# A selective-scan block with a mixture of experts: scan results move from PSUM to SBUF, and two PSUM banks change their use

**Profile.** One profiled execution on the slowest core, in us unless ns is written; L12 is line 12 of the kernel. 1 busy time (PEld: TensorE's weight loads), 2 busy tenths in 40 slices (PEclk: granted clock), 3 DMA queues, 4 the chain that ended last, 5 costly groups with the idle time before them and its releaser, 6 DMA issues.

```text
span 298.8 us, 3167 instructions
## 1 busy us (share of the span) xinstructions
PE 253.6 (85%) x900; PEld 145.2 (49%) x900; DVE 245.9 (82%) x329; ACT 204.7 (69%) x340; POOL 223.4 (75%) x139
## 2 busy tenths in 40 slices
PE   2897899977999989777999979779975597896994
PEld 2553344434644533334454534344864266595883
DVE  1866999885999999889697999898799859899321
ACT  1346598999675869998666399979337496947432
POOL 7072999969797989799976897999479868763020
PEclk9999999998999999998899999997999779799999
DMA  6926995076665000766930014785600000001001
GB/s 165 235 72 211 354 387 192 0 247 233 226 222 199 0 10 0 266 210 230 288 133 0 4 40 150 238 317 181 242 1 0 18 17 1 2 1 35 2 0 35
DMA packets 25517, 38.58 MB, mean 129 GB/s; under 512 B 1742, under 2 KB 8707, under 8 KB 25500
## 3 DMA queue, kind: packets, MB, share of 16 engines
q1 hardware_dynamic: 25248, 38.24, 38.3%
q0 software_dynamic: 96, 0.07, 0.2%
q10 hardware_dynamic: 156, 0.07, 0.1%
HBM read 37.06 MB, written 1.31 MB: 128 GB/s over the span
## 4 chain that ended last, share of the span: by engine, by line
PE 33%; DVE 32%; ACT 17%; issue 13%; POOL 3%; DVEq 0%; ACTq 0%; POOLq 0%
DVE h L975 12%; PE yacc L780 12%; PE bank L832 7%; DVE h_sb L975 7%; ACT decay L549 5%; DVE hc L1008 3%; PE bank L912 3%; ACT L538 2%; PE yacc L802 2%; ACT L583 2%; DVE h_sb L980 2%; DVE h L980 2%; POOL drive L449 2%; PE bank L847 1%; PE bank L921 1%
## 5 line engine op out<-in xcount | busy, mean ns | idle before, releaser
L449 POOL TENSOR_TENSOR drive<-wdt,bcbc 128x1024 f32<-128x1024 f32 x63 | 147.4, 2358 | 22.2 <-DVE h L975 11.8
L975 DVE TENSOR_TENSOR_SCAN h<-decay,drive 128x512 f32<-128x512 f32 x82 | 97.0, 1218 | 14.4 <-ACT decay L549 7.7
L780 PE MATMUL yacc<-hc,ident 128*128 128x512 f32 (+1 forms) x240 | 96.1, 534 | 14.0 <-DVE hc L1008 12.0
L549 ACT ACTIVATE decay<-dt,a_neg 128x512 f32<-128x512 f32 x96 | 63.8, 685 | 25.6 <-DVE h_sb L975 17.0
L780 PEld LDWEIGHTS yacc<-hc,ident 128*128 128x128 f32 x240 | 44.9, 195 | 51.6 <-issue 28.8
L1008 DVE TENSOR_TENSOR hc<-h,bcbc 128x1024 f32<-128x1024 f32 x46 | 56.3, 1224 | 1.4
L462 POOL TENSOR_TENSOR hcp<-h_sb,bcbc 128x1024 f32<-128x1024 f32 x16 | 37.7, 2355 | 13.2 <-DVE h_sb L975 10.1
L557 ACT ACTIVATE decay<-dt,a_neg 128x255 f32<-128x255 f32 (+1 forms) x64 | 27.4, 465 | 19.6 <-DVE h L975 6.8
L975 DVE TENSOR_TENSOR_SCAN h_sb<-decay,drive 128x512 f32<-128x512 f32 x28 | 32.9, 1208 | 1.8 <-ACT decay L549 1.8
L780 PE MATMUL yacc<-hcp,ident 128*128 128x512 f32 (+1 forms) x80 | 31.2, 521 | 0.0
L832 PE MATMUL bank<-xnT,w_conv 128*128 128x512 f32 x64 | 28.8, 594 | 1.7 <-ACT xnT L642 1.1
(11 more groups left out here) (136 smaller groups left out, 319.2 us busy)
## 6 DMA issues: line engine op xcount, KB each, us to landing
bcbc<-bc_scratch SPq DMA_DIRECT2D x64, 512.0 KB, 6.3
xin<-in_L_attn_x_dram SPq DMA_DIRECT2D x8, 128.0 KB, 5.1
w_e<-in_L_ffn_w_dram SPq DMA_DIRECT2D x2, 512.0 KB
out_dram<-res SPq DMA_DIRECT2D x6, 128.0 KB, 2.4
yg<-in_L_attn_conv_w_dram SPq DMA_DIRECT2D x1, 512.0 KB, 7.2
w_s<-in_L_ffn_sw_dram SPq DMA_DIRECT2D x3, 128.0 KB
w_in<-in_L_attn_W_in_dram SPq DMA_DIRECT2D x1, 256.0 KB, 3.5
bc_scratch<-small SPq DMA_DIRECT2D x4, 64.0 KB, 1.6
```

The source lines that it names most:

```text
L449: nc.gpsimd.tensor_tensor(out=by_state(drive[:, g % DRIVES], states), in0=wdt[:, b % 2, hf, t0:t0 + size].unsqueeze(1).broadcast_to([128, ...
L549: fn(decay[r % DECAYS][:, :], dt[:, b % 2, hf, :], ACT.Exp, scale=a_neg[:, hf, n:n + 1]).then_inc(decay_ok, 1)
L780: ins = mm(y, ident[:, :], by_state(product(g), states)[:, i], start=(first and i == 0), stop=(last and i == states - 1))
L975: v.tensor_tensor_scan(hs_out[:, k], decay[r % DECAYS][:, :], drive[:, g % DRIVES, k], 0.0, ALU.mult, ALU.add).then_inc(scan_ok, 1)
```

**Old kernel.**

| | us |
|---|---|
| median of 3 runs | 299.34 (298.41 to 301.34) |
| the profiled execution | 300.57 |
| its span | 298.8 |
| TensorE busy | 253.6 (85%) |
| VectorE busy | 245.9 (82%) |
| GpSimd busy | 223.4 (75%) |
| ScalarE busy | 204.7 (69%) |

**Task.**

```python
x = x + mamba(layernorm(x))                  # x: 4 x 512 x 128
x = x + ffn(layernorm(x))

def mamba(x):                                # E = 256 inner channels, N = 16 states
    xn = layernorm(x) * ln_g + ln_b
    u, z = split(xn @ W_in)
    u2 = silu(causal_conv4(u) + conv_b)
    dt_lo, Bm, Cm = split(u2 @ W_xp)
    dt = softplus(dt_lo @ W_dt + b_dt)
    A = -exp(A_log)
    # for every channel e and state n, along the 512 tokens:
    h[t] = exp(dt[t] * A) * h[t-1] + (dt[t] * u2[t]) * Bm[t]
    y[t] = sum_n h[t, n] * Cm[t, n] + u2[t] * D_param
    return x + res_scale * ((y * silu(z)) @ W_out)

def ffn(x):                                  # one shared expert, 8 experts of which 2 by token number
    shared = (silu(x @ sw1 + sb1) * (x @ sw3 + sb3)) @ sw2 + sb2
    routed = mean of the 2 experts gelu(x @ w1[e] + b1[e]) @ w2[e] + b2[e]
    return (shared + routed) / 2
```

**Change tried.** The PSUM tile h becomes an SBUF tile of the same shape. Its two banks go to a fourth decay row and a third bank of the ring. The state at the half of the last sequence (h_end) is taken with an addition of zeros in place of a copy. The halved second expert weights are written over the weights themselves. Three memsets go from GpSimd to VectorE, and the load of the convolution taps from SyncE's queue to ScalarE's. In the lists, the first sequence's and the last sequence's jobs are reordered; the store of the next to last sequence but one (and its last transpose) moves to the last sequence's list, and six matmuls that only keep TensorE busy are dropped near the end.

```diff
-DECAYS, DRIVES, HCS, BANKS = 3, 3, 3, 2
+DECAYS, DRIVES, HCS, BANKS = 4, 3, 3, 3
 FIRST = {
-    "PE": [("warm", 10), ("cols", 0), ("tr1", 0), ...
+    "PE": [("cols", 0), ("warm", 8), ("tr1", 0), ...
-    "ACT": [("cols", 0), ("tr1", 0), ("a_exp", 0), ...
+    "ACT": [("a_exp", 0), ("cols", 0), ("tr1", 0), ...
 EARLY = {
-    "PE": {... 9: [("tr1", 3)], 10: [("z0", 1), ("z1", 1)],
-           11: [("hot", 8)], 12: [("bias", 0)], 14: [("hot", 12)]},
+    "PE": {... 9: [("tr1", 3)],
+           10: [("hot", 8)], 11: [("hot", 8)], 12: [("bias", 0)], 13: [("z0", 1), ("z1", 1)], 14: [("hot", 12)]},
-    "ACT": {... 8: [("xres", 0)], 9: [("tr1", 3), ("xres", 1)], 10: [("z", 1)],
-            13: [("bias", 0)], 14: [("e2h", 0)], 15: [("xres", 2)], 19: [("xres", 3)]},
+    "ACT": {... 9: [("tr1", 3)], 11: [("xres", 0)],
+            12: [("bias", 0)], 13: [("e2h", 0)], 14: [("z", 1)], 16: [("xres", 1)], 33: [("xres", 2)], 48: [("xres", 3)]},
 TAIL = {
-    "PE": {... 12: [("fo1", 2), ("fo2", 2), ("tr2", 3)],
-           14: [("bt", 2), ("sh", 3), ("gh", 3)], 15: [("eh", 3)]},
+    "PE": {... 2: [("hot", 8), ("bt", 1)], ... 11: [("fo1", 2), ("fo2", 2)], 12: [("tr2", 3)],
+           13: [("bt", 2), ("sh", 3)], 14: [("eh", 3), ("gh", 3)]},
-            13: [("fo", 2), ("tr2", 3)], 14: [("silu", 3), ("sh", 3), ("gelu", 3)], 15: [("eh", 3), ("silu", 4)]},
+            12: [("fo", 2), ("tr2", 3)], 13: [("silu", 3), ("sh", 3), ("gelu", 3)], 14: [("eh", 3), ("silu", 4)]},
...
 LAST = {
-    "PE": [... ("fo2", 3), ("hot", 6), ("tr2", 4), ...
+    "PE": [... ("fo2", 3), ("tr2", 4), ...
...
+        h = sb("h", [128, 2, T])
...
-        h = ps("h", [128, 2, T])
         decay = [ps(f"decay{i}", [128, T]) for i in range(DECAYS)]
         bank = [ps(f"bank{i}", [128, T]) for i in range(BANKS)]
-        spare = {"gh": h[:, 0], "eh": decay[0], "fo": decay[2]}
+        spare = {"gh": decay[1], "eh": decay[0], "fo": decay[2]}
...
-                        v.tensor_copy(h_end[:, hf, n0:n0 + states], by_state(hs_out, states)[:, :, T // 2 - 1]).then_inc(end_ok, 1)
+                        v.tensor_tensor(out=h_end[:, hf, n0:n0 + states], in0=by_state(hs_out, states)[:, :, T // 2 - 1],
+                                        in1=zeros[:, 0:states], op=ALU.add).then_inc(end_ok, 1)
```

More of the change, by code:

```diff
@@ L54 @@
 EARLY = {
-    "PE": {0: [("dt1", 0)], 4: [("cols2", 0)], 5: [("tr1", 2)], 9: [("tr1", 3)], 10: [("z0", 1), ("z1", 1)],
-           11: [("hot", 8)], 12: [("bias", 0)], 14: [("hot", 12)]},
+    "PE": {0: [("dt1", 0)], 4: [("cols2", 0)], 5: [("tr1", 2)], 9: [("tr1", 3)],
+           10: [("hot", 8)], 11: [("hot", 8)], 12: [("bias", 0)], 13: [("z0", 1), ("z1", 1)], 14: [("hot", 12)]},
     "DVE": {0: [("tr1", 1)]},
-    "ACT": {1: [("sp1", 0)], 3: [("u", 1)], 4: [("cols2", 0)], 5: [("tr1", 2), ("diag", 0)], 8: [("xres", 0)], 9: [("tr1", 3), ("xres", 1)], 10: [("z", 1)],
-            13: [("bias", 0)], 14: [("e2h", 0)], 15: [("xres", 2)], 19: [("xres", 3)]},
+    "ACT": {1: [("sp1", 0)], 3: [("u", 1)], 4: [("cols2", 0)], 5: [("tr1", 2), ("diag", 0)], 9: [("tr1", 3)], 11: [("xres", 0)],
+            12: [("bias", 0)], 13: [("e2h", 0)], 14: [("z", 1)], 16: [("xres", 1)], 33: [("xres", 2)], 48: [("xres", 3)]},
     "POOL": {2: [("wdt1", 0)]}, "SP": {},
@@ L83 @@
 TAIL = {
[3 rows of a table removed]
[3 rows of a table added]
     "ACT": {3: [("xn2", 2)], 4: [("tr2", 2)], 5: [("s", 2)], 7: [("g", 2)], 9: [("eu", 2)], 11: [("xn2", 3)],
[5 rows of a table removed]
[4 rows of a table added]
+    "SP": {4: [("store", 1)], 14: [("store", 2)]},
 }
 LAST = {
[1 row of a table removed]
[1 row of a table added]
            ("fo0", 4), ("fo1", 4), ("fo2", 4), ("bt", 4)],
@@ L178, in order @@
             if c < LATE - 1 or u < N * LATE:
-                yield from ((s, c) for s in FFN[engine].get(u - N * (c + 1), []))
+                yield from ((s, c) for s in FFN[engine].get(u - N * (c + 1), [])
+                            if c < LATE - 2 or s not in ("bt", "store"))
         yield from TAIL[engine].get(u - N * LATE, [])
@@ L236, in build @@
         w_s1, w_s3, w_s2 = sb("w_s1", [128, HID]), sb("w_s3", [128, HID]), sb("w_s2", [128, HALF, D])
-        w_e1, w_e2h = sb("w_e1", [128, EXPERTS, 128]), sb("w_e2h", [128, EXPERTS, 128])
+        w_e1, w_e2 = sb("w_e1", [128, EXPERTS, 128]), sb("w_e2", [128, EXPERTS, 128])
         bias_rows, misc = sb("bias_rows", [EXPERTS + 1, D]), sb("misc", [128, T])
@@ L261, in build @@
         h_sb, hcp = (sb(n, [128, 2, T]) for n in ("h_sb", "hcp")) if ON_POOL else (None, None)
-        w_e2, yg = sb("w_e2", [128, EXPERTS, 128]), sb("yg", [128, HALF, T])
+        yg = sb("yg", [128, HALF, T])
+        h = sb("h", [128, 2, T])
         taps = yg[:, :, :].rearrange("p h t -> p (h t)").rearrange("p (e k) -> p e k", k=TAPS)
@@ L355, in _ @@
                     sp.dma_start(w_in[:, :], W_in).then_inc(in_w_in, 16)
-                    sp.dma_start(taps.rearrange("p e k -> p (e k)"),
-                                 conv_w.rearrange("e k -> (e k)").partition_broadcast(128)).then_inc(in_w_in, 16)
             for i, vec in enumerate((D_param, sb1, sb3, b1)):
@@ L422, in _ @@
             pool.dma_start(xp_in[:, :, :], W_xp.rearrange("(h p) r -> p h r", p=128)).then_inc(in_w_mid, 16)
-            link(nc.gpsimd.memset(w_dt[:, :], 0.0))
+            pool.wait_ge(zero_ok, 1)
             pool.dma_start(w_dt[ROW_DT:ROWS, :], W_dt).then_inc(in_w_mid, 16)
@@ L435, in _ @@
             nc.gpsimd.memset(xnT[:, :, 0:TAPS - 1], 0.0).then_inc(pad_ok, 1)
-            nc.gpsimd.memset(w_xp[:, :, :], 0.0).then_inc(zero_ok, 1)
-            nc.gpsimd.memset(small[:, :, :], 0.0).then_inc(zero_ok, 1)
             def unit(g):
@@ L518, in _ @@
             fn = nc.scalar.activation
+            act.dma_start(taps.rearrange("p e k -> p (e k)"),
+                          conv_w.rearrange("e k -> (e k)").partition_broadcast(128)).then_inc(in_w_in, 16)
             for i, vec in enumerate((ln_g, ln_b, conv_b, b_dt)):
@@ L633, in _ @@
                     act.wait_ge(in_w_ffn, 16 * 10)
-                    fn(w_e2h[:, :, :], w_e2[:, :, :], ACT.Identity, scale=0.5).then_inc(e2h_ok, 1)
+                    fn(w_e2[:, :, :], w_e2[:, :, :], ACT.Identity, scale=0.5).then_inc(e2h_ok, 1)
                 elif s == "a_exp":
@@ L673, in _ @@
                     if b == 0:
-                        act.wait_ge(zero_ok, 2)
+                        act.wait_ge(zero_ok, 3)
                     fn(small[0:ROWS, b % 2], m[0:ROWS, :], ACT.Identity).then_inc(small_ok, 1)
@@ L771, in accumulate @@
                     pe.wait_ge(yg_ok, 2 * b + 2 * (t0 // size) + hf)
-                if n0 + states == N:
+                if n0 == (states if g >= PAIRS else N - states):
                     pe.wait_ge(diag_ok, HALF)
@@ L803, in _ @@
                 elif s == "cols":
+                    pe.wait_ge(const_ok, 1)
                     pe.wait_ge(in_vecs, 16 * 4)
@@ L920, in _ @@
                         hidden = he[:, e, :] if b < LATE else half_he(b, e)
-                        ins = mm(of_class(m[:, tokens_of(b)])[:, classes_of(e), :], w_e2h[:, e, :],
+                        ins = mm(of_class(m[:, tokens_of(b)])[:, classes_of(e), :], w_e2[:, e, :],
                                  hidden.rearrange("p (k i) -> p k i", k=2), start=False, stop=(e == EXPERTS - 1))
@@ L955, in stats @@
                 dve.wait_ge(mv_ok, done + len(cs))
+            v.memset(w_dt[:, :], 0.0).then_inc(zero_ok, 1)
+            v.memset(w_xp[:, :, :], 0.0).then_inc(zero_ok, 1)
+            v.memset(small[:, :, :], 0.0).then_inc(zero_ok, 1)
             for item in order("DVE"):
@@ L1023, in _ @@
                     dve.wait_ge(in_w_mid, 32)
-                    dve.wait_ge(zero_ok, 1)
+                    dve.wait_ge(zero_ok, 2)
                     for hf in range(HALF):
```

**Effect.** The kernel now needs 9.0% more time.

The changed kernel takes 325.99 us (median of 4 runs, 325.0 to 327.92) against 298.88 us of the kernel before (median of 4): a ratio of 1.0898, with a 95% interval of 1.0817 to 1.0979. The kernel before has a fast and a slow state, up to 2% apart (beside the experiments 295.26 to 299.36 us in 6 runs and 300.6 to 301.14 us in 7), and its profile is of a slow run, while the ratios compare fast runs alone and so are not the quotients of the medians printed. The profiled execution of the changed kernel took 325.0 us, with a span of 323.1 us in place of 298.8.

What follows compares the result with a forecast made beforehand. It took VectorE and GpSimd, both close to full in the scan stages, as the bound: 299.3 + 36 for exclusion - 7 for gains = 328 us, put at 330 for possible waits, with a range of 290 to 345.

Steps and rivals of the forecast that it cites:

- The two engines are both nearly full in the scan stages: Scan stages: VectorE and GpSimd busy 55.2 and 54.5 of one sequence's 60 us, so mutual exclusion lengthens every sequence.
- A product of two SBUF tiles can be shut out as a copy was shut out: VectorE's hc, now reading two SBUF tiles, may exclude GpSimd's SBUF reads; shown by rows only for a tiny copy.
- The size of it: Per sequence, some 12 hc products of 1.22 us add 14.7 to GpSimd's 54.5: 69.2 us against 60; 36 for four.
- waits for a running GpSimd product: VectorE's waits for GpSimd may add some time, taking the sum of 328 us to 330.
- What the change gives back: Fourth decay row: 4 us counted of 11.9 us of waits; reordered start and end and third ring bank: maybe 3 more.
- the forecast's own rows: Beside a GpSimd product, a tiny copy from SBUF took 1.97 us and ended with it; from PSUM, 0.16 us.
- The strongest rival: Only copies exclude GpSimd, products of two SBUF tiles do not: about 290 us; chance of faster by over 1%: 0.36.

**Why the prediction was right.**

The main cause of the loss is that VectorE's product with the C rows got its second input in SBUF, and a VectorE instruction with two SBUF inputs and a GpSimd instruction that reads SBUF run one after the other. With the scan results moved to SBUF and nothing else of note, the kernel took 334.23 us, 1.1214 times the time before (1.1102 to 1.1325), with the 46 products at 1987 ns in place of 1224. With the same scans writing SBUF but the products reading a PSUM tile it took 300.21 us, 1.0078 times, with the products back at 1224 ns.

- *The two engines are both nearly full in the scan stages, so what makes them exclude each other lengthens every sequence.* Right. The 46 products lost 35.3 us and GpSimd's 63 drive products 33.5 us. These are two sides of one exclusion and are not added up. On VectorE's side, 42.3 us more busy (35.3 in the products, 7.9 in the eight tiny reads of h_end, the rest 0.9 less), less 18.0 us of idle time that it no longer had (52.9 us before, 34.9 after), is the 24.3 us by which the span grew.

- *A product of two SBUF tiles can be shut out as a copy was shut out.* Right; it was the open step, since before the only product of two SBUF tiles on VectorE that was looked at ran while GpSimd was idle. After, a product that started 0.74 us into a drive product took 2.69 us and ended 1.07 us after it; one that started first took 1.22 us, and the drive product behind it 3.32. With GpSimd's drive products replaced by memsets, a product started during a memset took 1.22 us, and one started during a GpSimd product 3.33 us. The Trainium skill, "SBUF — State Buffer", section "SBUF: two separate sides", says that whichever of such a pair starts first gets the shared ports of SBUF for its whole instruction and the other fully blocks. Its section "Who interferes with whom" exempts a GpSimd instruction that only writes. The traces agree on both, to within some 0.15 us: the product that had to wait ended 1.07 us after GpSimd's instruction, not its whole 1.22, and none was held up beside a memset.

- *The size of it: 12 products of 1.22 us on top of GpSimd's 54.5 us make 69.2 us per sequence in place of 60, 36 us for four.* The sum came out, but in part by luck: two of its terms were each too large by 15 to 19 us, and cancel. The move alone cost 12.1%, about 36 us (0.1214 times 299), with an interval of 33 to 40. The forecast took from GpSimd the whole 1.22 us of every product, some 59 us in four sequences, and let the 5.5 us per sequence in which GpSimd had been idle take up 22 of them. In the single profiles GpSimd was busy for only 40.3 us more with the move alone (263.7 against 223.4), mainly because 34 of its 63 drive products were held up, by about 1 us each, and not one for each product of VectorE; and its idle time fell by only 6.7 us (from 75.4 to 68.7). From the first of the 46 products to the last it took 235.0 us before and 268.7 with the move alone, 33.7 more. The forecast added waits for a running GpSimd product on top; VectorE did have such waits, 0.77 us for each product, but that they cost something beside GpSimd's loss is not shown, and the point of 330 us was about 4 us too high.

- *What the change gives back: 4 us of the waits for decay rows and 3 us from the start, the end and the third bank.* Near in sum, but not shown part by part. From 334.23 us for the move alone to 325.99 for the whole change is 8.2 us, between runs made at different times. The single profiles split it so: from the first product to the last 6.2 us shorter (268.7 against 262.5), from the last product to the end 4.0 us shorter (27.7 against 23.7), and to the first product 0.9 us longer. The end is the reordered list's doing: with three decay rows, two banks and the results in PSUM, but the new lists, it was 23.8 us too. The waits of the scans into h for decay rows, 11.9 us before, were already down to 5.5 with the move alone and its three rows, and gone in the whole change, so no more than these 5.5 us were left for the fourth row to take. What the fourth row and the third bank bring by themselves is not settled: no run added them to the move with the old lists. The start gave nothing.

- *Left out of the forecast's sum:* the tiny reads of h_end. With h in SBUF the six from it took 1545 ns in the mean where the copies from PSUM took 161, and all eight make 7.9 us of VectorE's 42.3. It is the place of h that does it, not the addition of zeros that replaced the copy: with the move alone the copies took 1398 ns, and with h back in PSUM the additions took 161. That a copy from SBUF waits for GpSimd stood in the forecast's own rows.

The strongest rival, that only copies exclude GpSimd and products do not, would have given 290 us and did not come about. The range of 290 to 345 us reached to it, so it is the side and the point of 330 us that the result bears out, not the range.

**What to carry to other kernels.**

Where GpSimd reads SBUF nearly all the time, a VectorE instruction with two SBUF inputs can be paid twice: it waits for what GpSimd runs, and GpSimd's next instruction waits for it. Here each of the 46 products cost VectorE 0.77 us, and GpSimd's drive products lost about as much (33.5 us in all). Keeping one input in PSUM can be worth its banks: here the two banks for the scan results were worth 36 us, a fourth decay row, a third projection bank and the new order together about 8. Before moving a tile from PSUM to SBUF, count the SBUF inputs of all that reads it, not the cost of writing it, and look for plain copies from it too: those of four elements went from 161 to 1398 ns.

**What the runs showed that had not been expected.**

- Even a tiny instruction waits for the whole of GpSimd's: the addition that reads four elements per partition from h in SBUF took up to 2182 ns, where it took 162 at least.
- A scan with one input in PSUM and one in SBUF, which writes SBUF, is not touched by GpSimd's work: those over 512 columns into h or h_sb in SBUF took 1203 to 1209 ns in the mean in every run.
- The product itself takes about the same time from PSUM as from SBUF when nothing blocks it: 1224 ns against 1210 at least.
